# An attention stage in tiles of 92 tokens, with the mask added by a matrix product

## The diff under test

- The scores of a chunk are formed in three products of 92 queries by two whole sequences (138 keys), summed over the two halves of the channels, in PSUM tensor X in place of R. Blocks that do not belong to a query's sequence are masked as well.
- The mask (0 or -1e30, 92 x 414, bf16) is put into X first, by a product with a bf16 identity; the scores are added to it there.
- The scale of the scores stands in the sine and cosine tables of q (`sinq`, `cosq`). The instruction that scaled and masked the scores is gone; ScalarE and VectorE read X.
- v is projected in tiles of 92 tokens. The weighted sum puts tokens on partitions, its stationary operand being the weights `wp`; the bias b_p is a 93rd row of `vp`. Its result is added to `h` out of PSUM: the copy with the bias and the transposes back are gone.
- VectorE takes the softplus of chunk c-1 ahead of the rotation of k, and `xlo` ahead of the rotation's sum of q. ScalarE takes the three steps of the logarithm ahead of its copy of k. GpSimd takes the layer norm's steps ahead of the cosines of k.
- Before the first chunk there are four tables on GpSimd, four fills of `wp` on VectorE, loads of the mask in pieces and twelve small loads of b_p.

```diff
@@ TensorE
             def weighted_sum(c, u, cfirst):
 
                 pe.wait_ge(s["wp_done"], c + 1)
-                if not cfirst:
-                    pe.wait_ge(s["res_sb"], c)
-                for b in range(SEQ):
-                    for m in range(KD):
-                        i = nc.tensor.matmul(banks(O, T)[:, m, b * L:(b + 1) * L], vp[u][:, b, m * P:(m + 1) * P],
-                                             wp[u][:, b * L:(b + 1) * L], start=True, stop=True)
...
+                for t in range(TPC):
+                    col = t * (TT - L)
+                    if t:
+                        nc.tensor.matmul(tok3(O)[:, t, :], wp[u][0:TT, t - 1, col + L:col + L + TT], vp[u][0:TT, t - 1, :],
+                                         start=True, stop=False)
+                    i = nc.tensor.matmul(tok3(O)[:, t, :], wp[u][:, t, col:col + TT], vp[u][:, t, :], start=t == 0, stop=True)
                 i.then_inc(s["ao_ps"], 1)
@@ TensorE, attention
-                for b in range(SEQ):
+                for t in range(TPC):
                     for k in range(KD):
-                        xs = slice(b * L, (b + 1) * L)
-                        o = S[0:L, b * D:(b + 1) * D]
+                        xs = slice(t * TT, (t + 1) * TT)
+                        o = tok3(S)[:, t, :]
...
+                pe.wait_ge(s["lo_done"], c + 2)
+                nc.tensor.matmul(X[0:TT, 0:WT], idb[:], mskb[:], start=True, stop=False)
                 pe.wait_ge(s["qR_done"], c + 1)
-                for b in range(SEQ):
-                    bs = slice(b * L, (b + 1) * L)
+                for t in range(TPC):
                     for k in range(KD):
-                        i = nc.tensor.matmul(R[0:L, bs], qR[:, k, bs], kR[:, k, bs], start=k == 0, stop=k == KD - 1)
+                        i = nc.tensor.matmul(X[0:TT, t * WB:(t + 1) * WB], qR[:, k, t * TT:(t + 1) * TT],
+                                             kR[:, k, t * L:t * L + WB], start=False, stop=t == TPC - 1 and k == KD - 1)
                 i.then_inc(s["w_ps"], 1)
-                if not first:
-                    back_transpose(pe, c - 1, c + 1)
@@ ScalarE
-                nc.scalar.activation(wa[:], wm[:], ACT.Abs).then_inc(s["wa_done"], 1)
+                nc.scalar.activation(wa[:], X[0:TT, 0:WT], ACT.Abs).then_inc(s["wa_done"], 1)
...
             def attention(c, u, first, last):
+                if not first:
+                    log_term(c - 1)
...
-                    if z is zk and not first:
-                        log_term(c - 1)
...
-                if not first:
-                    result(c - 1, s["ao_ps"], c, bpt)
@@ VectorE
+            def add_weighted(c):
+
+                dve.wait_ge(s["ao_ps"], c + 1)
+                nc.vector.tensor_tensor(tiles(h, c), tiles(h, c), tok3(O), ALU.add).then_inc(s["res_added"], 1)
...
             def attention(c, u, first, last):
                 ln_stats(dve, c + 2, ahead(c + 2))
-                rotate(c, zk, 0, s["zk_done"], s["rk_cos"], s["rot_k"], kR, s["kR_done"], first)
                 if not first:
                     softplus(c - 1, 1 - u)
-                dve.wait_ge(s["kR_done"], c + 1)
-                rotate(c, zq, 1, s["zq_done"], s["rq_cos"], s["rot_q"], qR, s["qR_done"], first)
+                turn(c, zk, sinT, s["zk_done"], s["kR_done"], s["rot_k"], first)
+                rotate(c, 0, s["rk_cos"], s["rot_k"], kR, s["kR_done"], first)
+                turn(c, zq, sinq, s["zq_done"], s["qR_done"], s["rot_q"], first)
                 ln_lo(dve, c + 1, 1 - u)
+                rotate(c, 1, s["rq_cos"], s["rot_q"], qR, s["qR_done"], first)
                 dve.wait_ge(s["v_ps"], c + 1)
...
-                nc.vector.tensor_tensor(vp[u][:], S[0:L, :].rearrange("p (b n) -> p b n", b=SEQ),
-                                        bvp[:].unsqueeze(1).to_broadcast([L, SEQ, D]), ALU.add).then_inc(s["v_done"], 1)
-
-                dve.wait_ge(s["w_ps"], c + 1)
-                nc.vector.scalar_tensor_tensor(wm[:].rearrange("p (b l) -> p b l", b=SEQ),
-                                               R[0:L, 0:T].rearrange("p (b l) -> p b l", b=SEQ), SCALE,
-                                               msk[:].unsqueeze(1).to_broadcast([L, SEQ, L]),
-                                               ALU.mult, ALU.add).then_inc(s["wm_done"], 1)
+                nc.vector.tensor_tensor(vp[u][0:TT], tok3(S), bvp[:].unsqueeze(1).to_broadcast([TT, TPC, D]),
+                                        ALU.add).then_inc(s["v_done"], 1)
                 if not first:
-                    add_back(dve, c - 1, c - 1)
+                    add_weighted(c - 1)
@@ GpSimd
-                                        cosT[:].unsqueeze(1).unsqueeze(1).to_broadcast([P, KD, SEQ, L]),
+                                        (cosT, cosq)[i][:].unsqueeze(1).unsqueeze(1).to_broadcast([P, KD, SEQ, L]),
                                         ALU.mult).then_inc(cos_done, 1)
 
             for c in range(NCH):
+                ln_rstd(pool, c + 2)
                 cosines(c, 0)
-                ln_rstd(pool, c + 2)
                 cosines(c, 1)
```

More of the change, by code:

```diff
@@ L42 @@
 TPC = T // TT
+WB = 2 * L
+WT = TPC * WB
+WP = WB + L
 NTILE = NTOK // TT
@@ L65 @@
 BIG = 65536.0
-ROWS_PAD = 10136
+ROWS_PAD = 10144
 EPS = 1e-5
@@ L111, in fusion_kernel @@
         xlo = [sbuf(pre, f"xlo{u}", [P, KD, T], F32R) for u in range(2)]
+        scores_ = ExitStack()
+        mskb = sbuf(scores_, "mskb", [TT, WT], BF16)
+        idb = sbuf(scores_, "idb", [TT, TT], BF16)
+        cosq = sbuf(scores_, "cosq", [P, L])
+        sinq = sbuf(scores_, "sinq", [P, KD, L])
+        scores_.close()
         oT = sbuf(pre, "oT", [P, KD, T])
@@ L138, in fusion_kernel @@
         bvt = sbuf(pre, "bvt", [P, KD])
-        bpt = sbuf(pre, "bpt", [P, KD])
         b1t = sbuf(pre, "b1t", [P, KF])
@@ L164, in fusion_kernel @@
         vlo = sbuf(layers, "vlo", [P, KD, D], F32R)
-        bvx = sbuf(layers, "bvx", [P, KD, L])
-        bvp = sbuf(layers, "bvp", [L, D])
+        bvx = sbuf(layers, "bvx", [P, KD, TT])
+        bvp = sbuf(layers, "bvp", [TT, D])
         cosT = sbuf(layers, "cosT", [P, L])
         sinT = sbuf(layers, "sinT", [P, KD, L])
-        msk = sbuf(layers, "msk", [L, L])
         embed_ = ExitStack()
@@ L189, in fusion_kernel @@
         qR = sbuf(layers, "qR", [P, KD, T])
[L190 to L195, removed]
+        vp = [sbuf(layers, f"vp{u}", [TT + 1, TPC, D]) for u in range(2)]
+        wa = sbuf(layers, "wa", [TT, WT])
+        we = sbuf(layers, "we", [TT, WT])
+        wl = sbuf(layers, "wl", [TT, WT])
+        wp = [sbuf(layers, f"wp{u}", [TT + 1, TPC, WP]) for u in range(2)]
         hhi = sbuf(layers, "hhi", [P, KF, T], F32R)
@@ L271, in fusion_kernel @@
         quarter = [S[:, 0:512], S[:, 512:1024], R[:, 0:512], R[:, 512:1024]]
-        names = """first_loaded wp_a wp_b patch_a patch_b loaded late_loaded gam_done ginv_done patch0 patch1 txt0 txt1 set_hi set_gam set_dve set_act set_pe set_pool zero_ready quant passed
+        names = """first_loaded wp_a wp_b patch_a patch_b loaded late_loaded vp_bias wp_one masked tables gam_done ginv_done patch0 patch1 txt0 txt1 set_hi set_gam set_dve set_act set_pe set_pool zero_ready quant passed
         wp_hi wp_lo ehi_done elo_done e_ps e_emb e_txt e_tr e_h
         bn_done mv_done ve_done mn_done rstd_done nb_done xn_done xT_done hi_done lo_done
-        k_ps q_ps v_ps zk_done zq_done rk_cos rq_cos rot_k rot_q kR_done qR_done v_done w_ps wm_done wa_done we_done wl_done
+        k_ps q_ps v_ps zk_done zq_done rk_cos rq_cos rot_k rot_q kR_done qR_done v_done w_ps wa_done we_done wl_done
         wp_done ao_ps f_ps f_relu f_split f_down s_ps s_scan s_hi s_lo so_ps
@@ L331, in fusion_kernel @@
         assert all(c0 + n <= GPC * (j + 1) * CAP for j, (c0, n) in enumerate(CHUNKS))
-        N_FIRST, N_LOADED, N_LATE = 5, 9, 15
+        N_FIRST, N_LOADED, N_LATE = 5, 9, 13 + 2 * TPC
         KH = KP // 2
@@ L346, in fusion_kernel @@
         w2_st = oflat[:, 0:KF * D].rearrange("p (k n) -> p k n", k=KF)
+        msk = oflat[0:TT, KF * D:KF * D + WT]
         zrow = wflat[:, 4096:4096 + ROW]
@@ L409, in _ @@
             load_group(4)
-            for dst, src in ((bkt[:], b_k), (bqt[:], b_q), (bpt[:], b_p), (b1t[:], b1), (b2t[:], b2), (cosT[:], rot_cos),
+            for dst, src in ((bkt[:], b_k), (bqt[:], b_q), (b1t[:], b1), (b2t[:], b2), (cosT[:], rot_cos),
                              (sinT[:], rot_sin)):
@@ L413, in _ @@
             load_group(5)
-            for dst, src in ((msk[:], mask), (wr[:], w_r), (base[:], slotbase), (rev[:], revno), (upf[:], upper),
+            sp.wait_ge(s["masked"], 1)
+            for t in range(TPC):
+                n = L - t * (TT - L)
+                for dst, src in ((msk[0:n, t * WB:t * WB + L], mask[L - n:L, :]),
+                                 (msk[n:TT, t * WB + L:(t + 1) * WB], mask[0:TT - n, :])):
+                    sp.dma_start(dst, src).then_inc(s["late_loaded"], 16)
```

(107 more changed lines are left out.)

## What the kernel has to compute

```python
k = x @ Wk + bk
q = x @ Wq + bq
v = x @ Wv + bv
...
k = _rotate(k, cos_a, sin_a)
q = _rotate(q, cos_a, sin_a)
wei = jnp.einsum('bic,bjc->bij', k, q) * c ** (-0.5)
mask = jnp.tril(jnp.ones((t, t), dtype=bool))
wei = jnp.where(mask, wei, -jnp.inf)
wei = jax.nn.softplus(wei)
out = wei @ v
out = out @ Wp + bp
```

## Baseline

| What | us |
|---|---|
| Median of three runs | 1398.7 |
| The profiled execution's own time | 1402.85 |
| Its span | 1401.0 |
| TensorE busy, share of the span | 1345.7 (96%) |
| VectorE busy | 790.7 (56%) |
| ScalarE busy | 697.2 (50%) |
| GpSimd busy | 431.5 (31%) |
| From one chunk's first k product to the next one's (151.28 and 161.98) | 10.70 |
| VectorE: `rb` of q (two instructions); `kR`; `xlo` | 0.79; 0.76; 0.72 |
| VectorE: `h` plus result; layer norm statistics, both steps | 0.95; 1.38 |
| GpSimd: the layer norm's four steps, 155.53 to 157.78 | 2.25 |
| GpSimd: the three steps on a ternary weight | 0.48, 1.43, 0.85 |
| TensorE: first product of v to the first of the weighted sum (154.84 to 157.70) | 2.86 |

### One profiled run, no edit

How to read it: one execution, slowest core, us unless ns; L and a number is a source line. 1 busy time by engine, 2 the same in 40 slices (tenths; PEclk the granted TensorE clock), 3 DMA queues, 4 the chain that set the end, 5 groups by cost and what they waited for, 6 DMA issues and landing times.

```text
span 1401.0 us, 28317 instructions
## 1 busy us (share of the span) xinstructions
PE 1345.7 (96%) x9976; PEld 1322.5 (94%) x9976; DVE 790.7 (56%) x1976; ACT 697.2 (50%) x1539; POOL 431.5 (31%) x406
## 2 busy tenths in 40 slices
PE   8999998999988999799999999999999999999997
PEld 8989998899988999799999999999999999999997
DVE  5578887788877887334435435435435435435432
ACT  4645555788857666234434434434434434434432
POOL 2367666111100777751111111111111111111111
PEclk9999999999998999899999999999999999999999
DMA  7970001100001232443212213202213202210100
GB/s 265 260 142 0 0 0 57 65 0 0 0 9 34 76 87 78 141 110 97 71 23 89 73 23 91 65 13 81 72 22 91 66 15 82 68 21 7 11 10 9
DMA packets 89391, 84.91 MB, mean 61 GB/s; under 512 B 39876, under 2 KB 80256, under 8 KB 89072
## 3 DMA queue, kind: packets, MB, share of 16 engines
q1 hardware_dynamic: 44496, 70.08, 16.4%
q0 software_dynamic: 44544, 13.22, 6.5%
q10 hardware_dynamic: 288, 0.79, 0.2%
HBM read 56.84 MB, written 32.56 MB: 64 GB/s over the span
## 4 chain that ended last, share of the span: by engine, by line
PE 58%; DVE 1%; DMA 1%; ACT 1%; issue 0%; POOLq 0%; SPq 0%; DVEq 0%; ACTq 0%
PE S L559 7%; PE S L560 7%; PE S L561 7%; PE O L912 6%; PE O L914 6%; PE O L913 6%; PE R L559 6%; PE R L561 6%; PE R L560 6%; PE X L842 1%; DMA gr<-xrows 1%; DMA xrows<-rows,slot 0%; DVE gxlo L1542 0%; DVE hm L1593 0%; ACT gxhi L1116 0%
## 5 line engine op out<-in xcount | busy, mean ns | idle before, releaser
L1712 POOL DMA_INDIRECT out_h<-ys,tix x69 | 146.1, 2117 | 635.6 <-ACT ys L1163 390.9
L1593 DVE TENSOR_TENSOR hm<-gl,S 128x374 f32<-128x374 f32 (+1 forms) x144 | 78.3, 544 | 331.5 <-ACT gl L1173 331.5
L912 PE MATMUL O<-wohi,mhi 128*124 128x256 f32 (+3 forms) x792 | 224.4, 283 | 0.0
L914 PE MATMUL O<-wohi,mlo 128*124 128x256 f32 (+3 forms) x792 | 222.3, 281 | 0.0
L913 PE MATMUL O<-wolo,mhi 128*124 128x256 f32 (+3 forms) x792 | 222.3, 281 | 0.0
L559 PE MATMUL S<-gxhi,whi 128*128 128x374 f32 (+3 forms) x576 | 193.8, 336 | 6.7 <-DVE gxlo L1542 5.8
L560 PE MATMUL S<-gxlo,whi 128*128 128x374 f32 (+3 forms) x576 | 193.1, 335 | 0.0
L561 PE MATMUL S<-gxhi,wlo 128*128 128x374 f32 (+3 forms) x576 | 193.0, 335 | 0.0
L559 PE MATMUL R<-gxhi,whi 128*128 128x374 f32 (+1 forms) x480 | 160.3, 334 | 0.0
L560 PE MATMUL R<-gxlo,whi 128*128 128x374 f32 (+1 forms) x480 | 159.9, 333 | 0.0
L561 PE MATMUL R<-gxhi,wlo 128*128 128x374 f32 (+1 forms) x480 | 159.9, 333 | 0.0
(11 more groups left out here) (259 smaller groups left out, 3332.0 us busy)
## 6 DMA issues: line engine op xcount, KB each, us to landing
wst<-in_w SPq DMA_DIRECT2D x16, 1368.0 KB, 9.4
wost<-in_wo SPq DMA_DIRECT2D x8, 1280.0 KB
xrows<-wst SPq DMA_DIRECT2D x1, 9275.0 KB, 54.4
pst<-in_patches SPq DMA_DIRECT2D x7, 864.0 KB, 6.7
out_h<-h SPq DMA_DIRECT2D x16, 276.0 KB
gr<-xrows SPq DMA_DIRECT2D x16, 258.8 KB
gr<-xrows SPq DMA_DIRECT2D x24, 128.4 KB
gr<-xrows SPq DMA_DIRECT2D x8, 256.7 KB
```

The lines of the kernel that those rows point to most:

```text
L912: nc.tensor.matmul(o, lh, wohi[0:hn, i, :], start=i == 0, stop=False)
L914: ins = nc.tensor.matmul(o, ll, wohi[0:hn, i, :], start=False, stop=i == NH - 1)
L1593: nc.vector.tensor_tensor(hm[i % 2][0:hn, 0:n], gl[i % 2][0:hn, 0:n], banks((S, R)[i % 2], n, hn)[:, 1, :], ALU.mult).then_inc(s["hm_done" ...
L1712: pool.indirect_dma_start(out=out, out_offset=bass.IndirectOffsetOnAxis(tix[j][0:a, t:t + 1], 0), in_=(ys_first if first and j == 1 else y ...
```

## Timing with the edit

The kernel needs nearly the same time, 0.18% more.

| | Before | Changed |
|---|---|---|
| Median of 20 runs, us | 1399.27 | 1400.95 |
| Lowest to highest, us | 1397.55 to 1402.83 | 1397.39 to 1405.52 |
| Ratio to before, 95% interval | | 1.0018 [1.001, 1.0027] |
| Profiled execution, span, us | 1401.0 | 1403.7 |

The change made the kernel slower by 0.18%, with an interval from 0.10% to 0.27%: a small loss, about a quarter of the 6 us forecast.

What follows compares the result with a forecast made beforehand. The prediction took the VectorE and GpSimd chain from one qR to the next as the bound: 11.1 us a chunk, 0.4 more in each of 15, +6 us, start and end about cancelling, so 1405 us; range 1386 to 1414 us.

Steps and rivals of the forecast that it cites:

- the chain of VectorE and GpSimd: In each chunk, from one qR to the next: claimed to get longer and set the pace, at 11.1 us.
- 11.2 us for that chain: Per chunk, VectorE and GpSimd from qR to qR: 3.2 + 2.25 + 2.52 + 3.23 us, taken as 11.1 with some overlap.
- v's copy, residual, statistics: VectorE after qR: vp 0.9, the residual 0.95 and the statistics 1.38 us, 3.2 in all, before the norm.
- The norm on GpSimd: GpSimd after the statistics, now ahead of both cosines: 2.25 us.
- Both cosines: GpSimd after the norm, cosines of k and q: 1.26 us each, 2.52 in all.
- From there to qR's end: VectorE after the cosines: kR 0.76, sines of q 0.79, xlo 0.72 and qR 0.96, 3.23 us in all.
- cosines and VectorE's two-input sums shut each other out: GpSimd against VectorE: sines of k took 1.88 us beside the cosines, those of q 0.79 without; so VectorE's steps are added.
- TensorE's need: TensorE per chunk: 0.82 and about 0.7 us saved, 0.4, 0.3 and 0.2 given back, about 9.5 us needed.
- Start and end: Outside the chunks: tables and fills before the first add 1 to 2 us; the shorter end gives back about as much.

Runs made afterwards that it cites:

- the second trace: The changed kernel run once more, unaltered, for another trace: 1401.81 us, ratio 1.0012 to the kernel before.

## Review

### Why the prediction was right on what sets the pace and wrong on the size

The forecast was 1405 us, slower by 6 us, with a range of 1386 to 1414 us; measured were 1400.95 us, slower by 1.7 us or 0.18% by the medians. That lies within 0.2% of the kernel before, the outcome that had been given the smallest chance, 0.14.

**What sets the pace.** The prediction said that the chain of VectorE and GpSimd from one qR (the rotated queries) to the next would bound a chunk, since GpSimd would form the layer norm's deviation ahead of the cosines and not between them. That is why the chunks got no shorter, the main cause of the outcome, and it is shown. With the norm put back between the two cosines, and nothing else altered, the changed kernel took 1391.93 us, 0.6% less than before, and a chunk 10.25 us in place of 10.73. The kernel before, given only the new order, took 1420.5 us, and 11.8 us a chunk at full clock. With a third of v's products left out, TensorE waited 0.62 us more in each chunk, and chunks at full clock kept their 10.7 us. So the change's savings on TensorE and ScalarE could shorten nothing: in the steady chunks they were lost in the longer chain through GpSimd.

**The step that failed: 11.2 us for that chain, where 10.69 were measured.** The prediction took 11.1 of them, 0.4 us more than before in each of 15 chunks, and that was the whole of the 6 us. The chain came out at the 10.70 us that a chunk had taken before, so this loss did not come. Term by term, from the end of qR at 152.25 us to the end of the next at 162.94:

| Term | Predicted, us | Measured, us |
|---|---|---|
| v's copy, residual, statistics | 3.2 | 3.18 |
| To the norm's start | 0 | 0.09 |
| The norm on GpSimd | 2.25 | 1.48 |
| Both cosines | 2.52 | 2.71 |
| From there to qR's end (rest of kR, sines, xlo, qR) | 3.23 | 3.23 |
| Sum | 11.2 | 10.69 |

The mis-sized term is the norm, 1.48 us and not 2.25. The 2.25 us were taken from the kernel before, where its steps run beside VectorE's kR (the sum that forms the rotated keys): the step that forms the inverse deviation took 1.35 us there and the first step 0.39. In the new place the first step took 0.19 us, with VectorE idle, and the inverse deviation 0.88, beside the softplus's last step (`wp`, with one operand in PSUM). The trace before had this as well: ahead of the first chunk, with VectorE idle, the inverse deviation took 0.86 us at 58.45. An operation that moves needs its duration from where it goes. The last term agrees only by compensation: kR had 0.59 us left after the cosines in place of 0.76, qR took 0.88 in place of 0.96, and the sines of q took 1.09 in place of 0.79 beside GpSimd's ternary weights.

**That cosines and VectorE's two-input sums shut each other out** held. kR takes 0.76 us alone and took 1.73 where the cosines of q began 0.13 us ahead of it; it ended 0.59 us after them. The sines of k went from 1.88 to 0.81 us where they no longer ran beside the cosines. The Trainium skill says of this, in "SBUF — State Buffer", section "SBUF: two separate sides", that VectorE's operations with two operands in SBUF and GpSimd's share a port pair by an exclusive lock, held by whichever starts first for the whole instruction. By that rule kR is blocked until the cosines of q end, and the trace agrees for these two to within 0.17 us (0.59 left in place of 0.76).

**TensorE's need** was put at about 9.5 us a chunk. In the changed kernel it is 10.69 less its two waits (0.38 and 0.43), 9.88 us; with the norm put back TensorE was busy for 9.64 us of each 10.25. Before, it was busy for 10.20 of 10.70, a gap of 0.50 us where the prediction had read about 0.7. Leaving out the transposes back (0.82) and a quarter of v (0.67) saved what was said; the weighted sum (0.43 more), the scores (0.33 more) and the mask product (0.37) gave 1.13 us back and not 0.9.

**Start and end.** One to 2 us were added for tables and fills, and the same taken off for the shorter end. The first qR came 3.1 us later (2.45 in the second trace): the two pairs of fills held up the statistics to 68.1 us, the norm waited for them, and the cosines, whose k had been there at 66.9, for the norm, to 70.14 us. With the norm put back the first qR came 2.1 us earlier. The late start cost more than itself: TensorE had waited 3.8 us for xlo (the low part of the next chunk's inputs) when the first scores began, and in the chunk that followed its clock averaged 0.86 (0.76 in the second trace). That chunk took 12.02 us (12.93), against 10.94 at 1.00 in the kernel before. The end, from the last qR to the last residual, fell from 10.81 to 8.05 us (7.40); a part of this is the clock again, which averaged 0.75 there in the kernel before and 0.91 and 1.00 in the changed one. From the changed kernel, VectorE's fills and the statistics behind them:

```profile
64.35 1.23 DVE L1302 MEMSET wp<- 93x621 f32 x2
65.72 0.84 DVE L1305 MEMSET wp<- 29x414 f32 x2
66.60 1.08 DVE L490 BATCH_NORM_STATS2 st<-h 92x6 f32<-92x256 f32 x3
67.80 0.31 DVE L497 BATCH_NORM_AGGREGATE mv<-st 92x2 f32<-92x6 f32 x3
```

**That the kernel got slower at all was luck for the forecast.** The chunks were to cost 6 us and cost 0.4: 14 of them at 10.73 us against 10.70. What the loss is made of can only be estimated. From the traces it is 3.1 us of later start, 1.1 in the first chunk and 0.4 in the others, less 2.8 at the end: 1.8 us. From the second trace of the changed kernel it is 2.45, 2.0 and 0.4 less 3.4: 1.4 us. The medians are 1.7 and 2.5 us above the kernel before. The estimate leaves out the falls of the clock that need no change: the two chunks of 12.07 and 12.06 us in the trace of the kernel before, and those in the first feed-forward chunks, with which that stretch was longer by 3.0 and 1.1 us in the changed kernel and by 2.0 in the kernel before with only the norm moved. These falls make single traces differ by as much as the effect: the second trace's span, 1400.3 us, is shorter than that of the kernel before. Over all the executions the clock does not explain the medians, as far as its mean tells: that had a median of 0.984 in 21 executions of the kernel before, of 0.984 in the first 20 of the changed one and of 0.9855 in 12 later ones. No run altered the start or the end alone, so the parts of the 1.7 us are not shown one by one.

### What to carry to other kernels

Follow the chain through the engine with the lowest busy share too: GpSimd was busy for 30% of the span, and one move in its list of work decided whether the change won 0.6% or lost 0.2%. Before an operation is put ahead of another in an engine's list, see whose input comes later: here the norm's came after the cosines', and the order cost 0.48 us a chunk. A duration taken from a trace belongs to its neighbours: before moving an operation, look for the same one beside the work that it will run next to. And before two traces are compared stretch by stretch, compare their clocks: two chunks at the lower level made the kernel before look slower in the attention stage than the changed one.

### What was not expected of the hardware

Taking work away from an engine that is not the bound cost time. With a third of v's products left out the kernel took 5.1 us more than the changed one. In its chunks TensorE waited 0.8 to 1.2 us for xlo and 0.43 for qR, and its granted clock sometimes fell to the lower level, 1.2 GHz in place of 2.4, for a part of a chunk: three chunks of 15, besides the first, averaged 0.86 and took 11.9 to 12.0 us in place of 10.7. That this is where the 5.1 us went is likely and not shown, as the kernel before, with a wait of 0.5 us a chunk, had two such chunks in its trace too. The Trainium skill, "TensorE: Matmul & The Clock Gate", section "What's actually happening", says that the clock is set by how busy the engine has been of late; these runs agree, in so far as the falls named here came with waits. They also show that one wait does not decide it: after the same 2.13 us the clock stayed at 1.00 in the kernel before and averaged 0.58 and 0.77 in two executions of the changed kernel, and 0.77 in the kernel before with only the norm moved.
